# Sorting stage of a graph kernel: VectorE's twin products placed ahead of the bucket one-hot and the line steps

**Profile.** How to read it: one execution, slowest core, us unless ns; L and a number is a source line. 1 busy time by engine, 2 the same in 40 slices (tenths; PEclk the granted TensorE clock), 3 DMA queues, 4 the chain that set the end, 5 groups by cost and what they waited for, 6 DMA issues and landing times. The chain is left out here.

```text
span 3584.7 us, 85015 instructions
## 1 busy us (share of the span) xinstructions
PE 3043.0 (85%) x27502; PEld 2931.3 (82%) x27502; DVE 2468.4 (69%) x4900; ACT 1392.2 (39%) x4298; POOL 2011.3 (56%) x1848
## 2 busy tenths in 40 slices
PE   0788888888888888699999588888999979999997
PEld 0787888888788888688888478888888879999996
DVE  3788888888888887577777433344555547777885
ACT  0566666666666666122222122222333312222221
POOL 1566666666666666122212477777777777676540
PEclk9889888888988888899999799999999989999998
DMA  9233333333333323788888366666666657767762
GB/s 339 104 150 149 148 149 149 149 149 147 151 147 149 120 102 120 242 278 273 275 268 283 113 192 208 198 211 201 213 211 211 211 170 233 237 220 238 235 230 86
DMA packets 334000, 686.77 MB, mean 192 GB/s; under 512 B 42260, under 2 KB 120980, under 8 KB 333910
## 3 DMA queue, kind: packets, MB, share of 16 engines
q1 hardware_dynamic: 193352, 393.68, 31.8%
q0 software_dynamic: 84352, 245.17, 20.7%
q10 hardware_dynamic: 56206, 46.80, 4.0%
HBM read 388.30 MB, written 297.18 MB: 191 GB/s over the span
## 5 line engine op out<-in xcount | busy, mean ns | idle before, releaser
L1527 POOL DMA_INDIRECT r_rows<-x_rows,r_index x896 | 845.5, 944 | 340.4 <-issue 273.5
L825 PE MATMUL a_ps_rows<-a_window,a_at_hot 128*128 128x128 f32 x3808 | 614.3, 312 | 177.2 <-DVE a_at_hot L1032 172.8
L825 PEld LDWEIGHTS a_ps_rows<-a_window,a_at_hot 128*128 128x128 f32 x3808 | 540.3, 219 | 198.6 <-issue 142.2
L752 POOL DMA_INDIRECT lines<-a_rows,a_target x476 | 507.8, 1067 | 337.9 <-ACT a_rows L912 276.8
L912 ACT ACTIVATE a_rows<-a_ps_rows,a_weight 128x128 f32<-128x128 f32 x1904 | 543.5, 370 | 304.4 <-PE a_ps_rows L825 300.0
L1193 PE MATMUL b_ps_ax<-b_hot,b_part 128*128 128x128 f32 x3920 | 463.0, 278 | 47.0 <-DVE b_hot L1253 46.8
L1193 PEld LDWEIGHTS b_ps_ax<-b_hot,b_part 128*128 128x128 f32 x3920 | 447.1, 193 | 58.8 <-DVE b_hot L1253 31.5
L1773 DVE TENSOR_SCALAR r_at_hot<-r_ps_at,r_node_of 128x512 f32<-128x512 f32 x295 | 221.5, 751 | 368.3 <-PE r_ps_at L1544 349.5
L1586 PE MATMUL r_ps_sum<-r_hot,r_attr 128*128 128x128 f32 x3332 | 422.3, 278 | 40.4 <-DVE r_hot L1757 27.1
L1586 PEld LDWEIGHTS r_ps_sum<-r_hot,r_attr 128*128 128x128 f32 x3332 | 397.3, 194 | 40.7 <-issue 27.2
L696 POOL TENSOR_TENSOR a_picked<-a_hot,a_own_rank 128x1372 f32<-128x1372 bf16 x119 | 322.2, 2707 | 185.8 <-DVE a_picked L960 179.6
(11 more groups left out here) (175 smaller groups left out, 4794.8 us busy)
## 6 DMA issues: line engine op xcount, KB each, us to landing
b_part<-lines SPq DMA_DIRECT2D x98, 1320.0 KB, 7.9
r_attr<-edge_attr_dram SPq DMA_DIRECT2D x118, 896.0 KB
x_lines<-r_stage SPq DMA_DIRECT2D x98, 768.0 KB
x_lines<-empty_line SPq DMA_DIRECT2D x98, 512.0 KB
lines<-empty_line ACTq DMA_DIRECT2D x6, 4224.0 KB, 31.5
r_rows<-x_rows,r_index POOLq DMA_INDIRECT x896
a_window<-x_dram SPq DMA_DIRECT2D x119, 64.0 KB, 1.8
lines<-a_rows,a_target POOLq DMA_INDIRECT x476
```

The source lines that it names most:

```text
L752: pool.indirect_dma_start(lines, bass.IndirectOffsetOnAxis(target[:, q, g:g + 1], 0), rows[:, q, g, :], None)\
L825: done = pe.matmul(ps_rows[g % 2][:, r * P:(r + 1) * P], at_hot[:, g, r * P:(r + 1) * P], window[:, q, :], start=True, stop=True)
L1527: pool.indirect_dma_start(rows[:, q, t, :], None, x1_rows, bass.IndirectOffsetOnAxis(index[:, q, t:t + 1], 0)).then_inc(rows_gathered[q], 16)
```

**Timings so far.**

- median of 3 runs: 3584.4 us (3580.86 to 3586.0)
- profiled execution: 3586.49 us, span 3584.7 us
- PE busy: 3043.0 us, 85%
- DVE busy: 2468.4 us, 69%
- POOL busy: 2011.3 us, 56%
- ACT busy: 1392.2 us, 39%

**Reference program.**

```python
def L0(x, row, col, edge_vals, W, b):
    gathered = edge_vals[:, None] * x[col]
    return segment_sum(gathered, row, 12500) @ W + b

def L1(h, e_ij, src, dst, W1, b1, W2, b2, gamma, beta):
    u = segment_sum(h[src], dst, N) + segment_sum(e_ij, dst, N)
    out = relu(u @ W1 + b1) @ W2 + b2 + h
    return normed(out) * gamma + beta

x = layernorm(x + L0(x, src, dst, edge_weight, W, b))
x = layernorm(x + L1(x, edge_attr, src, dst, ...))
```

**Modification.** In each turn of VectorE's steady loop, the two twin operations of set n+3 are issued right behind the operations of `places_of(n+2)`, ahead of `buckets_of(n+4)`, `starts_of`, `targets_of` and `steps_to`. Before, they were the last of the turn. The operations, their sizes and their waits are the same, and so is the part ahead of the loop.

```diff
@@ -1049,6 +1049,8 @@
                     blocks_of(n + 3)
                 if has(n + 2):
                     places_of(n + 2, u)
+                if has(n + 3):
+                    twins_of(n + 3)
                 if has(n + 4):
                     buckets_of(n + 4, u)
                 if has(n + 3):
@@ -1057,7 +1059,6 @@
                     targets_of(n + 2, (q + 2) % TURNS, turn + (q + 2) // TURNS)
                 if has(n + 3):
                     steps_to(n + 3)
-                    twins_of(n + 3)
             dve.wait_ge(zeros_set, 5)
             buckets_of(0, 0)
             dve.wait_ge(made, 12)
```

**After the run.** The edit cost 7.5% of the run time.

The changed kernel takes 3850.4 us (median of 4 runs, 3846.35 to 3853.96), against 3583.2 us before (median of 4 runs). The ratio is 1.0745, 95% interval 1.0726 to 1.0764: 267 us slower, where 113 us faster was forecast. The profiled execution has a span of 3847.4 us.

What follows compares the result with a forecast made beforehand. A ring between GpSimd's product and VectorE bounds the 119 sorting sets: at most 1.57 us a set back, less overlap and TensorE's limit, leaves 0.95 us, 113 us in all. Predicted 3471 us, range 3415 to 3530 us.

Steps and rivals of the forecast that it cites:

- The ring that sets the pace: Sorting stage: GpSimd's product waits for VectorE's twins, VectorE waits 1.58 us for the product; at most 1.57 us a set returns.
- the forecast saving of 0.95 us a set: Sorting stage: a set falls from 11.25 to 10.3 us, times 119 sets 113 us saved.
- That the product could start right behind the third scatter: GpSimd, sorting stage: twins end about 1.6 us sooner, so the product starts at about 703.9 us, using 1.57 us idle.
- That the overlap would cost about half a microsecond a set: GpSimd's product beside the bf16 bucket one-hot may lose half a microsecond; a scatter beside the row one-hot lost about 0.7 us.
- The half microsecond of the sum: Taken off the sorting stage's gain of at most 1.57 us a set, for the product lying beside the bucket one-hot.
- something that is not wanted soon: VectorE's turn, sorting stage: bucket one-hot, targets and line steps come 0.7 us later, and none is wanted soon.
- TensorE as the next limit: Sorting stage: TensorE, busy 9.5 us a set at mean clock 0.88, becomes the limit below about 10 us in low-clock stretches.
- The strongest way to the other side: Sorting stage: product and one-hot delay each other over 1.5 us, TensorE clock falls; sets 11.4 us, kernel 3600 us; slower 0.03.

**Why the prediction was wrong.**

**The main cause.** In the changed kernel GpSimd's 2.7 us product starts right behind a scatter, and VectorE's fill or line steps of the same turn (two operations that take 0.15 and 0.55 us by themselves) fall into this unbroken stretch of GpSimd. One of them is held until the product is done, in 73 of the 74 sets between 200 and 1200 us. The two take 3.56 us a set in place of 0.70. When the product of the changed kernel was made to wait for the line steps, with VectorE's order left as it was, the kernel took 3586.6 us, 1.0007 of the time before (0.9997 to 1.0017). With that overlap gone, the whole loss of 267 us is gone. And when the product waited only for the operation ahead of the fill, so that fill and line steps began first while GpSimd was idle, the kernel took 3536.3 us.

**The ring that sets the pace: right in kind, less in size.** The prediction read that the product waits for the twin products, VectorE for the product, and that an earlier product shortens the set. VectorE's wait for the product did fall, from 1.39 to 0.03 us a set. And with the twins ahead of the line steps only, where nothing on VectorE is held, the kernel took 3523.6 us, 60 us less than before. But the forecast saving of 0.95 us a set, 113 us, was reached by no run: this one saved 0.5 us a set, and VectorE still waited 1.1 us a set for the product.

**That the product could start right behind the third scatter: right.** It starts 0.02 us behind it. This is just what did the harm: GpSimd goes from scatter to product without a break in which VectorE's operation could start unhindered.

**That the overlap would cost about half a microsecond a set: the step that failed.** The prediction weighed the product against the bucket one-hot, by a scatter that was stretched by 0.7 us beside the row one-hot. It had the right kind of trouble, but the wrong pair, the wrong sufferer and the wrong size. The pair is the product and what VectorE does next. The sufferer is VectorE, the engine with the least slack. The size is the rest of the longer operation, 2.6 us for a held fill and 3.1 us for held line steps, which wait out the end of the scatter too; it is not a share of the shorter one. The half microsecond of the sum came to 2.86 us a set. The line steps were called something that is not wanted soon; nobody wants them soon, as a run with them put off to the next turn showed (3544.4 us), but VectorE works in order, and while they are held the two heats behind them are held too. With VectorE 9.4 us a set busy, a hold of 2.86 us takes it to over 12 us and cannot stay hidden.

**The sum a set, from the two traces.** Fill and steps held: +2.86 us. VectorE's wait for the product: -1.36. Its idle time before the heats, nearly all of it a wait for TensorE: +0.75 (72.7 us in 74 sets against 20.5 in 89). Its wait for TensorE before the block counts: +0.17 (12.5 us in 74 sets). That is 2.4 us. From product to product the sets of this stretch take 13.61 us in place of 11.23, 2.38 us more; over the whole stage it is 2.24.
**TensorE as the next limit: open.** The prediction put that limit at about 10 us a set. No run came down to it. With the line steps put off to the next turn the set took 10.9 us, with TensorE's clock at 0.84 and 0.75 us a set of VectorE waiting for it. With the twins ahead of the line steps only it took 10.7 us, with the clock at 0.92 and 0.12 us of such waiting. So 10.9 us is no limit that TensorE sets by itself.

**The strongest way to the other side** was seen but priced too low and made of the wrong parts: it gave 3600 us, with product and bucket one-hot holding each other up and TensorE at less clock, and a chance of 0.03 for slower. In the changed kernel the one-hot takes 0.88 us as against 0.87 and the product 2.72 as against 2.70.

**What the Trainium skill says of it.** "SBUF — State Buffer", section "Who interferes with whom", states that VectorE and GpSimd share one pair of ports under an exclusive lock, held for a whole instruction: whoever comes first keeps it and the other blocks fully, and a VectorE instruction with two SBUF inputs contends with a GpSimd instruction that reads SBUF. The traces agree: the fill has two SBUF inputs and went from 0.15 to 2.76 us beside a product of 2.72 us, and one that began 0.56 us behind the start of a product was held for 2.53 us, to the product's end. The heats, which read PSUM, are not held: in the kernel before, two of a set's four lay beside the product and took 1.40 us together, where the mean of one is 746 ns. "VectorE: DVE Perf Modes", section "Mode 2×_2P — use both read ports for one tensor", states that a tensor_scalar from SBUF can use both read ports and one from PSUM cannot. That fits the line steps, which have one large SBUF input and are held all the same, and which take 547 ns for the 512 elements that cost the heats 746 ns from PSUM; which mode they ran in no row shows.

**What to carry to other kernels.**

Before an operation of GpSimd that reads and writes SBUF is moved forward, list what VectorE does in the whole stretch that it will then cover, by where the operands lie. Here two comparisons from PSUM ran on beside the product (1.40 us together), while an operation of one element a partition from SBUF was held to the end of it (0.15 us became 2.76), with all that was queued behind. In these runs it depended on which engine was first, and that hung on tenths of a microsecond: let the short VectorE operation start first, while GpSimd is idle, or put only PSUM reads under the long one. An idle stretch of one engine that ends in a wait may be what keeps two engines apart, so price the overlap at the length of the longer operation.

**What the runs showed of the hardware that was not expected.**

- Two GpSimd instructions back to back hold VectorE like one. With the product cut in two halves of 1.45 us each, the fill was held for 2.90 us through both, and the kernel took 3850.2 us as against 3850.4 with one.
- A scatter followed by a product does the same. In 46 of 74 sets the line steps' record began some 0.63 us ahead of the product, while a scatter was under way, and lasted 3.63 us, to 0.29 us past the product's end. Beside a product alone, with VectorE 0.2 to 0.3 us ahead, they lasted 0.54 us.
- The price is lopsided. With VectorE's line steps first, GpSimd's product lost 0.1 to 0.2 us (2.84 and 2.91 us on average in place of 2.70); with scatter and product first, VectorE lost 2.86 us a set.
- A scatter holds a VectorE operation by itself, but only in its later part. In the kernel whose line steps were put off to the next turn, a `tensor_scalar` of 14 elements from SBUF to SBUF (a_row, 0.17 us) fell beside a scatter of 0.96 us in 62 sets. In the 51 in which it started up to 0.49 us behind the scatter it kept its length (0.16 to 0.20 us); in the 11 in which it started 0.52 to 0.61 us behind, it took 0.33 to 0.41 us and ended with the scatter. A `tensor_tensor` with two SBUF inputs (a_col) kept its 0.17 us beside a scatter even when it started 0.69 us behind it. One of the 11:

```profile
714.75 0.96 POOL L752 DMA_INDIRECT lines<-a_rows,a_target  x1 [1.17 <-ACT a_rows L912]
715.32 0.36 DVE L995 TENSOR_SCALAR a_row<-a_place 128x14 bf16<-128x14 f32 x1
```
